# A two-layer graph network on one core: who issues the first layer's stores, and the order of TensorE's work in the last layer

### What does this kernel compute?

```python
# x: (50000, 256) f32; src, dst: (25000,) i32, dst sorted; edge_attr: (25000, 20); N = 50000, D = 256
# first layer: edges (row=src, col=dst)
filt = silu(edge_attr @ Wf1 + bf1) @ Wf2 + bf2
msg  = x[col] * filt
agg  = segment_sum(msg, row, N)
h    = silu(agg @ Wu1 + bu1) @ Wu2 + bu2
bn   = gamma * (h - mean(h)) * rsqrt(var(h) + 1e-5) + beta        # over the nodes
x1   = layernorm(x + (x + bn))
# last layer: edges src -> dst
e    = relu((x1[dst] - x1[src]) @ theta_w.T + theta_b + x1[src] @ phi_w.T + phi_b)
out  = segment_max(e, dst, N), 0 for a node without an edge
return layernorm(x1 + out)
```

### What was edited?

In the first layer the store of each tile's rows moves from ScalarE's queue (lag 4) to the sync engine's, behind the load of the tile six further on. In the last layer the source gathers and the destination gathers count on semaphores of their own; TensorE transposes and multiplies the source rows first, and the destination rows come behind them, with the rows of the tile before between destination transposes and destination product. ScalarE makes the mask between its copies of the two. The destination gather on GpSimd has a new wait, on the destination transposes of two tiles back. The indices and tails of the first four tiles are made ahead of VectorE's loop. Some semaphores are merged.

```diff
@@ sync engine @@
-            pipeline(sp, NT, 4, [(0, load_edges(0, l0))])
+            def store_rows(t):
+                s = t.slot(2)
+                sp.wait_ge(l0["d"], 2 * (t.n + 1))
+                sp.dma_start(d_sorted.rearrange("(t g p) d -> t p g d", g=SUB, p=P)[t.n],
+                             d_rows[:, s, :, :]).then_inc(l0["stored"][s], 16)
+
+            pipeline(sp, NT, 4, [(0, load_edges(0, l0)), (6, store_rows)])
@@ GpSimd, gather1 @@
+                if t.k is not None or t.c > 1:
+                    wait(pool, l1["xt2_bank"], 2 * (t.n - 1))
+                    pool.nop(nofuse=True)
                 gather([ends_i[:, q, 1, g:g + 1].bitcast(U32) for g in range(SUB)], x1_tab,
-                       gathered2[:, q], l1["gathered"][s])
+                       gathered2[:, q], dst_gathered[s])
@@ TensorE, last layer @@
-            def edge_rows(t):
-                s = t.slot(2)
-                pe.wait_ge(M["gathered"][s], 128 * t.turn(2) + 128)
+            def source_rows(t):
+                s = t.slot(2)
+                pe.wait_ge(M["gathered"][s], 64 * t.turn(2) + 64)
                 for c in range(KC):
                     wait(pe, M["xt"], 2 * (t.n - 1) + c + 1)
                     for g in range(SUB):
                         mm = pe.transpose(bank[1 + c][:, g * P:(g + 1) * P],
                                           gathered[:, s, g, c * P:(c + 1) * P], ident[:, :])
                     mm.then_inc(M["xt_bank"], 1)
+                wait(pe, M["sum"], 2 * (t.n - 2) + 1)
+                same_rows(M, same_bank1)(t)
+
+            def source_mlp(t):
+                pe.wait_ge(M["xt"], 2 * (t.n + 1))
+                for o in range(KC):
+                    wait(pe, M["best"], 2 * (t.n - 1) + o + 1)
+                    for c in range(KC):
+                        pe.matmul(bank[5 + o][:, :], w_src[:, c, o * P:(o + 1) * P], xt[:, t.slot(2), c, :],
+                                  start=(c == 0), stop=False)
+
+            def destination_rows(t):
+                pe.wait_ge(dst_gathered[t.slot(2)], 64 * t.turn(2) + 64)
                 for c in range(KC):
                     wait(pe, M["xt2"], 2 * (t.n - 1) + c + 1)
                     for g in range(SUB):
                         mm = pe.transpose(bank[3 + c][:, g * P:(g + 1) * P],
                                           gathered2[:, t.slot(4), g, c * P:(c + 1) * P], ident[:, :])
                     mm.then_inc(M["xt2_bank"], 1)
-                wait(pe, M["sum"], 2 * (t.n - 2) + 1)
-                same_rows(M, same_bank1)(t)
-
-            def edge_mlp(t):
-                s = t.slot(2)
-                pe.wait_ge(M["xt"], 2 * (t.n + 1))
+
+            def destination_mlp(t):
                 pe.wait_ge(M["xt2"], 2 * (t.n + 1))
                 for o in range(KC):
-                    wait(pe, M["best"], 2 * (t.n - 1) + o + 1)
                     for c in range(KC):
-                        pe.matmul(bank[5 + o][:, :], w_dst[:, c, o * P:(o + 1) * P], xt2[:, s, c, :],
-                                  start=(c == 0), stop=False)
-                        mm = pe.matmul(bank[5 + o][:, :], w_src[:, c, o * P:(o + 1) * P], xt[:, s, c, :],
+                        mm = pe.matmul(bank[5 + o][:, :], w_dst[:, c, o * P:(o + 1) * P], xt2[:, t.slot(2), c, :],
                                        start=False, stop=(c == KC - 1))
                     mm.then_inc(M["e_bank"], 1)
...
-            pipeline(pe, NT, 4, [(0, edge_rows), (1, best_rows), (0, edge_mlp)])
+            pipeline(pe, NT, 4, [(0, source_rows), (0, source_mlp), (0, destination_rows), (1, best_rows),
+                                 (0, destination_mlp)])
@@ ScalarE, first layer @@
-            def store_rows(t):
-                s = t.slot(2)
-                act.wait_ge(L["d"], 2 * (t.n + 1))
-                act.dma_start(d_sorted.rearrange("(t g p) d -> t p g d", g=SUB, p=P)[t.n],
-                              d_rows[:, s, :, :]).then_inc(L["stored"][s], 16)
-
-            pipeline(act, NT, 4, [(3, silu_z), (4, squares), (4, store_rows), (1, same_copy(L, same_bank0, L["agg"]))])
+            pipeline(act, NT, 4, [(3, silu_z), (4, squares), (1, same_copy(L, same_bank0, L["agg"]))])
@@ ScalarE, last layer, copies @@
+                same_copy(M, same_bank1, M["best"], ACT.Identity, scale=FAR, bias=low[:, 0:1])(t)
                 for c in range(KC):
                     act.wait_ge(M["xt2_bank"], 2 * t.n + c + 1)
                     act.copy(xt2[:, s, c, :], bank[3 + c][:, :]).then_inc(M["xt2"], 1)
-                same_copy(M, same_bank1, M["best"], ACT.Identity, scale=FAR, bias=low[:, 0:1])(t)
@@ VectorE @@
-                wait(dve, L["gathered"][t.slot(2)], 64 * n * (t.turn(2) - 1))
+                wait(dve, L["gathered"][t.slot(2)], 64 * (t.turn(2) - 1))
+                if L is l1:
+                    wait(dve, dst_gathered[t.slot(2)], 64 * (t.turn(2) - 1))
...
-            pipeline(dve, NT, 4, [(0, lambda t: ends(t, M, OTHER1, 2)), (3, last_rows), (2, max_edges), (0, lambda t: tails(t, M, KEY1))])
+            for c in range(4):
+                ends(Tile(c), M, OTHER1, 2)
+                tails(Tile(c), M, KEY1)
+
+            def later(stage):
+                return lambda t: None if t.k is None and t.c < 4 else stage(t)
+
+            pipeline(dve, NT, 4, [(0, later(lambda t: ends(t, M, OTHER1, 2))), (3, last_rows), (2, max_edges),
+                                  (0, later(lambda t: tails(t, M, KEY1)))])
```

More of the change, by code:

```diff
@@ L269, in build @@
         s_wt_used = sem("weights_copied")
-        s_z0 = sem("z0_ready")
+        s_act_single = sem("single_results_of_scalar_engine")
         s_h0 = sem("single_results_in_psum")
@@ L295, in build @@
                             "tails", "tail_step", "ends"))
+        dst_gathered = [sem(f"destination_rows_gathered_{i}") for i in range(2)]
         s_sum = sem("column_sums")
         s_bn = sem("batch_norm_step")
-        s_bn_sd = sem("batch_norm_sd")
         nd = {k: sem(f"node_{k}") for k in ("index", "scaled", "z", "stats", "moments", "spread", "sd",
@@ L303, in build @@
         nd_out = [sem(f"node_out_{i}") for i in range(SLOTS)]
-        s_pad_row = sem("pad_rows_written")
+        s_rows_set = sem("pad_rows_and_rows_in_order_written")
         s_out_end = sem("last_node_rows_of_out_stored")
@@ L307, in build @@
         s_order_pe = sem("inversions_summed")
-        s_in_order = sem("edges_stored_in_order")
         s_placed1 = sem("sorted1_complete")
@@ L364, in _ @@
             sp.wait_ge(s_const, 8)
-            sp.dma_start(sorted0[EP:EP + 1, :], pad_row[:, :]).then_inc(s_pad_row, 16)
-            sp.dma_start(sorted1[EP:EP + 1, :], pad_row[:, 0:W1]).then_inc(s_pad_row, 16)
+            sp.dma_start(sorted0[EP:EP + 1, :], pad_row[:, :]).then_inc(s_rows_set, 16)
+            sp.dma_start(sorted1[EP:EP + 1, :], pad_row[:, 0:W1]).then_inc(s_rows_set, 16)
             sp.wait_ge(s_pay, 1)
             sp.dma_start(sorted1[0:EP, :].rearrange("(p t) w -> p (t w)", p=P),
-                         pay[:, 1, :, :].rearrange("p t w -> p (t w)")).then_inc(s_in_order, 16)
+                         pay[:, 1, :, :].rearrange("p t w -> p (t w)")).then_inc(s_rows_set, 16)
             sp.wait_ge(s_wt_used, 6)
@@ L390, in body @@
                             sp.wait_ge(sort_s[a]["scattered"][i], 16 * SUB * ((NT + 1 - i) // 2))
-                        sp.wait_ge(s_pad_row, 32)
+                        sp.wait_ge(s_rows_set, 48)
                     sp.dma_start(edge[:, s, :, 0:WT[a]], sorted_rows[a][t.n]).then_inc(ly["edges_in"][s], 16)
@@ L549, in _ @@
             pipeline(pool, NN + 1, SLOTS, [(0, node_stage(gather_nodes))])
-            pool.wait_ge(s_in_order, 16)
+            pool.wait_ge(s_rows_set, 48)
             pool.wait_ge(s_order, 3)
@@ L713, in _ @@
             mm.then_inc(s_wt, 1)
-            pe.wait_ge(s_z0, 1)
+            pe.wait_ge(s_act_single, 1)
             for c in range(KC):
@@ L892, in _ @@
                 mm = act.activation(z0_wide[:, c, :], before[:, :], ACT.Silu, scale=0.0, bias=cols[:, 1, c:c + 1])
-            mm.then_inc(s_z0, 1)
+            mm.then_inc(s_act_single, 1)
             def sort(a, so):
@@ L996, in squares @@
                                    scale=is_last[:, t.slot(4), g:g + 1]).then_inc(L["sq"], 1)
-            def store_rows(t):
-                s = t.slot(2)
-                act.wait_ge(L["d"], 2 * (t.n + 1))
-                act.dma_start(d_sorted.rearrange("(t g p) d -> t p g d", g=SUB, p=P)[t.n],
-                              d_rows[:, s, :, :]).then_inc(L["stored"][s], 16)
-            pipeline(act, NT, 4, [(3, silu_z), (4, squares), (4, store_rows), (1, same_copy(L, same_bank0, L["agg"]))])
+            pipeline(act, NT, 4, [(3, silu_z), (4, squares), (1, same_copy(L, same_bank0, L["agg"]))])
             act.wait_ge(s_bn, BN_SCALE - 2)
-            act.activation(bn_col[:, 3, :], bn_col[:, 3, :], ACT.Sqrt).then_inc(s_bn_sd, 1)
```

(3 more changed lines are left out.)

### What does the profiler show before the change?

The page is one execution under the profiler, slowest core; times in us unless marked ns, Lnnn a source line. Parts: engine busy times, 40 slices in busy tenths (PEclk is TensorE's granted clock), DMA queues, the critical chain, the costliest instruction groups (busy, mean ns, idle before and its releaser), DMA issues.

```text
span 2193.9 us, 34851 instructions
## 1 busy us (share of the span) xinstructions
PE 1846.7 (84%) x8237; PEld 1106.5 (50%) x8285; DVE 1555.7 (71%) x4951; ACT 1056.5 (48%) x2361; POOL 1413.1 (64%) x1502
## 2 busy tenths in 40 slices
PE   6899999869999999899999999668777777767774
PEld 4798989746666665322222222244444444444432
DVE  9988888759999999788888888734444444444453
ACT  0344444324344444477777777734444344444442
POOL 3366666655454443577777777477777777777774
PEclk9999999979999999999999999888899899999897
DMA  3121222266666665499999999832333333333331
GB/s 83 38 76 70 75 73 75 77 180 183 180 180 185 184 174 173 153 331 342 336 340 348 339 344 344 279 93 75 88 87 93 94 94 98 96 98 98 98 100 62
DMA packets 270648, 352.97 MB, mean 161 GB/s; under 512 B 113135, under 2 KB 170987, under 8 KB 270474
## 3 DMA queue, kind: packets, MB, share of 16 engines
q1 hardware_dynamic: 178074, 182.90, 26.4%
q0 software_dynamic: 65856, 141.45, 20.7%
q10 hardware_dynamic: 26672, 28.09, 3.9%
HBM read 210.46 MB, written 180.47 MB: 178 GB/s over the span
## 4 chain that ended last, share of the span: by engine, by line
POOL 26%; PE 24%; issue 18%; DVE 14%; DMA 12%; ACT 3%; POOLq 1%; SPq 1%; DVEq 1%; ACTq 0%
POOL gathered_all L503 9%; PE bank L666 8%; POOL node_x_all L503 6%; POOL out_dram L516 6%; POOL layer_all L541 5%; DMA gathered_all<-in_x_dram,ends_i 4%; DMA layer_all<-d_sorted,node_i 4%; DVE layer_all L1294 3%; PE bank L846 2%; DMA out_dram<-node_x_all 2%; PE bank L848 2%; PE bank L690 2%; PE bank L595 2%; DVE layer_all L1372 2%; DVE stats L1383 2%
## 5 line engine op out<-in xcount | busy, mean ns | idle before, releaser
L541 POOL DMA_INDIRECT layer_all<-d_sorted,node_i x392 | 391.1, 998 | 151.8 <-issue 108.1
L503 POOL DMA_INDIRECT gathered_all<-in_x_dram,ends_i x196 | 205.7, 1049 | 217.4 <-DVE ends_i L1228 165.5
L1020 ACT ACTIVATE node_x_all<-bank,neg,inv 128x256 f32<-128x256 f32 x392 | 224.6, 573 | 56.7 <-DVE neg L1403 56.7
L495 POOL DMA_INDIRECT sorted<-pay_t,place_i x196 | 195.3, 996 | 75.8 <-issue 68.0
L503 POOL DMA_INDIRECT gathered_all<-x_tab,ends_i x196 | 188.5, 962 | 81.6 <-issue 54.2
L516 POOL DMA_INDIRECT out_dram<-layer_all,tail_i x196 | 195.6, 998 | 68.7 <-issue 58.8
L809 PE MATMUL bank<-layer_all,ident 128*128 128x512 f32 x392 | 199.2, 632 | 43.9 <-DVE layer_all L1372 43.2
L1022 ACT ACTIVATE layer_all<-bank,neg,inv 128x256 f32<-128x256 f32 x392 | 225.8, 576 | 0.0
L503 POOL DMA_INDIRECT node_x_all<-x_tab,ends_i x196 | 185.2, 945 | 59.7 <-issue 58.2
L805 PE MATMUL bank<-node_x_all,ident 128*128 128x512 f32 x392 | 223.0, 651 | 0.0
L846 PE MATMUL bank<-h_xt,w_dst 128*128 128x512 f32 x392 | 217.3, 638 | 0.3 <-ACT h_xt L1053 0.3
(11 more groups left out here) (193 smaller groups left out, 3676.2 us busy)
## 6 DMA issues: line engine op xcount, KB each, us to landing
node_x_all<-in_x_dram SPq DMA_DIRECT2D x97, 512.0 KB, 6.0
x_tab<-layer_all SPq DMA_DIRECT2D x194, 256.0 KB, 3.5
out_dram<-node_x_all SPq DMA_DIRECT2D x194, 256.0 KB, 4.3
edge<-sorted SPq DMA_DIRECT2D x49, 520.0 KB, 4.2
d_sorted<-layer_all ACTq DMA_DIRECT2D x49, 512.0 KB, 3.2
layer_all<-d_sorted,node_i POOLq DMA_INDIRECT x392, 4.6
sorted<-pay_t,place_i POOLq DMA_INDIRECT x196, 2.4
gathered_all<-in_x_dram,ends_i POOLq DMA_INDIRECT x196
```

What stands on the lines that cost most here:

```text
L503: pool.indirect_dma_start(out=to[:, g, :], out_offset=None, in_=table, in_offset=bass.IndirectOffsetOnAxis(ap=idx[g], axis=0)).then_inc(do ...
L541: pool.indirect_dma_start(out=node_d[0:rows, s, j, :], out_offset=None, in_=d_sorted, in_offset=bass.IndirectOffsetOnAxis(ap=node_i[0:rows ...
L1020: act.activation(node_x[0:rows, s, j, :], z(j, rows), ACT.Identity, scale=inv[0:rows, s, 1, j:j + 1], bias=neg[0:rows, s, 1, j:j + 1])
```

### How long did it take before?

| what | before |
|---|---|
| median of 3 runs | 2195.5 us |
| the profiled execution's own time / its span | 2195.68 us / 2193.9 us |
| TensorE busy | 1846.7 us (84%) |
| VectorE busy | 1555.7 us (71%) |
| ScalarE busy | 1056.5 us (48%) |
| GpSimd busy | 1413.1 us (64%) |
| first gather of the node stage | 893.69 us |
| first gather of the last layer | 1426.35 us |

### What was expected?

GpSimd was taken to limit the last layer, and a chain of indices, gather, landing and VectorE work the first. 2195.5 - 4.9 (tail) - 0.9 (first layer) gave 2189.7; predicted 2190 us, range 2183 to 2201.

### Did it help?

The kernel now needs 1.2% more time.

The changed kernel takes 2222.94 us (median of four runs, 2216.15 to 2226.89) against 2195.28 us before (2193.87 to 2197.58): ratio 1.0118, 95% interval 1.0103 to 1.0134. It is slower; faster was predicted, 2190 us with a range of 2183 to 2201. The profiled execution is the quickest of the four, 2216.15 us with a span of 2214.4 us, so the traces show 20.5 us of the 27.7.

What follows compares the result with a forecast made beforehand.

Steps and rivals of the forecast that it cites:

- the first layer's term of the sum: First layer: store issued by the sync engine leaves some tenths of a microsecond sooner, node stage starts perhaps 1 us sooner; 0.9 subtracted.
- the danger: First layer: edge loads queue behind each store, adding 0.5 us per landing, about 12 us, ending at 2202; slower had 0.16.
- The last layer's steady state: Last layer's 49 tiles: GpSimd is the limit, waiting only 9.9 us for other engines, so reordering TensorE gains nothing.
- the extra wait in front of the destination gathers: GpSimd, last layer: asks for a tile two steps back, already done, so it hides in the 0.30 us of issue.
- The tail: End of last layer: source rows and products made before destination rows land bring the second scan 4.9 us earlier, to 2165.1.
- The early node loads: Between first layer and node stage: they come behind the last store but are needed only after the batch norm.

### Why was the prediction wrong?

**The main cause.** The sync engine works its orders one by one. Put behind the edge load of a later tile, the store makes it wait until the store's rows are computed, and the next edge load waits with it. The load of 520 KB then starts about a microsecond behind the last gather of the tile, where before it started 3.4 us ahead of it. The landing, from the start of that gather to the arrival of its rows, grows from 4.21 us to 5.12 us on average. VectorE waits for about one such landing in two tiles, its wait for gathered rows grows from 38.0 to 56.4 us, and the node stage behind the first layer starts 20.9 us later. The changed kernel took 2222.9 us. With the store one tile later in the sync engine's order, in the same queue, the kernel took 2193.3 us; with the store back on ScalarE it took 2194.6 us, and 2226.5 us when the load was still held for the store's rows.

**The step that failed** is the first layer's term of the sum. The prediction held that ScalarE's issue is not on the chain (the chain's rows show none) and that the store would leave some tenths of a microsecond sooner from the sync engine, and the node stage start about 1 us sooner. It started 20.9 us later. No run shows the earlier store: in the rows read it starts 0.09 us behind the last gather before the change and 0.08 us after it, and from the layer's last gather to the node stage it was 33.4 us before and 33.7 us after. The prediction looked at what leaves the path and not at what the engine that takes the store over had still to issue. It did name the danger, edge loads that queue behind the store and fall on the gather's landing, but as the unlikely side, and put it at 0.5 us a landing, about 12 us in all, and 2202 us, one above its own range. The trace has 0.91 us a landing; once in two of 49 tiles that is 22.3 us, near the 20.9 us by which the stage came later.

**What a queue is worth.** That the store changed its queue made little difference by itself. With the load clear of the landing the kernel took 2194.6 us with the store in ScalarE's queue and 2193.3 us with it in the sync engine's; with the load held for the store's rows it took 2226.5 us and 2222.9 us. This agrees with the Trainium skill, "DMA: Bandwidth & Descriptors", section "Issuing engines are not separate DMA queues": transfers started by ScalarE, the sync engine or GpSimd all run on the same 16 DMA engines and interleave. By that section, starting transfers on several engines at once saves only the time that it takes to start them. The traces show besides that an order which waits moves the orders behind it on its engine.

**The last layer's steady state** was right. GpSimd is the limit there, the issue gap between two of its transfers is 0.3 us before and after, and the extra wait in front of the destination gathers hides in it. With the new order of TensorE but the store left on ScalarE the kernel took 2194.6 us, 0.9993 of the kernel before (0.9983 to 1.0002).

**The tail** of the last layer, shortened because TensorE works the source rows before the destination rows, was right in kind and too large in size. Predicted were 4.9 us. From the start of the last gather to the start of the last scatter it was 29.6 us before (2152.80 to 2182.42) and 26.7 us after (2176.24 to 2202.91): 3.0 us less. GpSimd reached that last gather 1.4 us later, counted from the layer's first, so that 1.6 us are left. Why it came later there is not shown. The 4.9 us took it that the source products would be done when the destination rows land. The timeline of the tail after the change shows that they are not:

```profile
2174.56 1.97 PE L835 MATMUL bank<-ident,gathered_all 128*128 128x128 f32 x8 [3.17 <-DMA gathered_all<-x_tab,ends_i]
...
2176.24 0.95 POOL L508 DMA_INDIRECT node_x_all<-x_tab,ends_i  x1 [0.30 <-issue]
...
2177.66 5.32 PE L846 MATMUL bank<-h_xt,w_src 128*128 128x512 f32 x8 [0.71 <-ACT h_xt L1059]
...
2182.82 1.04 PE L854 MATMUL bank<-ident,node_x_all 128*128 128x128 f32 x8
...
2184.58 3.70 PE L862 MATMUL bank<-h_xt,w_dst 128*128 128x512 f32 x8
...
2199.04 0.98 POOL L521 DMA_INDIRECT out_dram<-layer_all,tail_i  x1 [4.12 <-ACT layer_all L1050]
```

The destination transposes start 6.6 us behind the start of the last gather; before the change TensorE had the last tile's rows 3.3 us behind it (2152.80 to 2156.09). The source products stood between, and they ran slowly: eight matmuls took 5.32 us, the eight of the destination 3.70 us a little later. The table of stretches has the granted clock (us, busy times of the engines, then clock, DMA share, GB/s):

```profile
2174.00:2178.00 4.00, 2.73 (x13) 2.41 (x14) 1.79 (x2) 4.00 (x9) 3.09 (x4) 0.52 0.35 106
2178.00:2183.00 5.00, 5.00 (x10) 2.07 (x10) 0.00 (x0) 0.29 (x1) 3.78 (x5) 0.71 0.27 93
2183.00:2189.00 6.00, 5.28 (x24) 2.92 (x22) 4.14 (x15) 1.67 (x4) 3.66 (x4) 1.00 0.26 93
```

TensorE had waited 3.17 us for the source rows; the clock was 0.52 in the stretch that begins there, close to the lower of its two levels, 1.2 GHz, and full again from 2183. The clock had fallen in the tail before the change too (0.58 from 2156 to 2164), so its fall is not new. New is that the source products meet it, ahead of the destination transposes.

**The early node loads**, now behind the last store, cost little, as predicted: the node stage took 533.8 us for 532.7 us.

What stays open: the traces don't tell whether the landing is longer because the load takes DMA engines or because it takes memory from the gather, nor which of the load's two parts (the 520 KB of rows or the many small keys) does it. With the load held and ScalarE issuing the store, the node stage started 12 us later than in the changed kernel, while the median time was only 3.5 us longer and the runs overlap; whether the second engine or the load's start closer to the gather (0.6 us behind it for 1.2 us) did that is open. The 7 us between the profiled execution and the median of the changed kernel stand in no trace.

### What carries over to other kernels?

Before an order is moved to an idle engine, read what stands behind it there: on an engine that works in order, a wait for fresh data moves every later transfer, and a transfer with plenty of room for itself can still land on one that has none. Read from the timeline which transfer the slowest engine waits for, and keep large loads off its landing; one lag more in the pipeline was all that it took here, and it turned a ratio of 1.0118 into 0.9986.

### What did the runs show of the hardware?

A load of 520 KB that started about 1 us behind a gather, in another queue and to another buffer, went with a landing of 5.12 us on average, and of 5.68 us where it started closer behind and ScalarE issued the store. With the load 3.4 us ahead the landing was 3.99 to 4.22 us in four kernels, and in the changed kernel's last tiles, with no load near, it was 3.89 and 4.10 us. The store started within about 0.1 us of the gather in the rows of all these kernels. Mean DMA use does not show this: between 450 us and the end of the stage the DMA share was 0.60 before and 0.59 after. Which of two queues carried the store changed the median by 1.2 us with the load clear of the landing, and by 3.5 us with it held.
